# Two-layer graph kernel on one core: input products over all 128 rows, layer-two turns as 128x128 transposes

## The chip, the cores and the metric

One core of one Trainium2 chip runs the whole program, in float32. The time is that of one execution on the device in microseconds. TensorE multiplies and writes to PSUM, ScalarE and VectorE copy and calculate, SyncE's queue (SP) issues the loads, and ScalarE's queue issues the stores.

## What is computed

`x` is 8192 x 64, `adj` is 8192 x 8192, both weights are 64 x 64.

```python
def _L0_gnn_ref(x, adj, weight):
    agg = adj @ x
    return agg @ weight

def _L1_gnn_ref(g_data, g_adj, W):
    a = g_adj + jnp.eye(n)
    deg = a.sum(axis=1)
    dinv = jnp.where(deg > 0, deg ** (-0.5), 0.0)
    a_norm = dinv[:, None] * a * dinv[None, :]
    out = a_norm @ g_data
    return out @ W

x = _layernorm(x + _L0_gnn_ref(x, adj, L0_gnn_weight), axis=-1)
x = _layernorm(x + _L1_gnn_ref(x, adj, L1_gnn_W), axis=-1)
```

## The kernel before

The adjacency matrix is cut into 8 blocks of 1024 output rows, each of 32 chunks. A chunk is 256 source rows by 1024 output rows, 1 MB. SBUF has 17 slots for chunks (`slots`); the last two hold the transposed input `xT` at first, so that 15 are free at the start, and the two come free with the first use of a chunk. A load (line 324) waits until the chunk that had its slot has been used (`chunk_used`, counted by TensorE). All loads are issued in order by SP's queue; 340 of them, since 84 chunks are loaded a second time.

The program has these stages.

*Set-up.* The weights are folded with the centring of the layer norm into small matrices (lines 332 to 339), which ScalarE and VectorE copy to `from_x` and `from_agg` (lines 430 to 432, 507 to 511).

*Input products.* `xT` has the first 4096 columns of the transposed input on partitions 0 to 63 and the other 4096 on partitions 64 to 127. For each of 64 tiles of 128 rows, one product (line 353) has 64 rows and 128 columns of `xT` as the stationary operand and the 192 columns of `from_x` as the moving one, and gives three pieces: `y` (what layer one multiplies the adjacency by), `g` (the centred input) and the start of `z`. All tiles of the first half come first. Four tiles make a group, which fills two PSUM banks. Even groups are copied out by ScalarE (lines 438 to 440), odd ones by VectorE (lines 518 to 520), three copies each; TensorE waits for the copies of the group two before it.

*The stream.* TensorE goes through a list of steps that `make_plan` writes out. A use of a chunk for one layer is four products (line 377), two for each of two 128-row source tiles, side by side in two column halves of the array, each 512 columns wide. A use for both layers at once is four products over the whole array (line 364). A product of float32 operands is two instructions in the profile. Layer two of a block can use a chunk only when its source rows have gone through layer one (`z_ready`); this is why some chunks are used for both layers, some are kept in their slots, and some are loaded again.

*Turns.* When the sums of a layer for a block are complete, ScalarE copies them out of PSUM to `agg_sb` in two halves of 64 partitions (line 456; which half of the partitions comes first is `half_of`), two uses later in the plan TensorE turns them into rows, and VectorE adds them to `g` or `z`. For layer one a turn is also a product with `from_agg` (line 393, moving operand of 128 columns). For layer two it is a product with a 64 x 64 identity matrix (line 396, moving operand of 64 columns), four of 64 stationary rows from each half; the first four wait for the first half alone. VectorE scales and adds (lines 563, 571, 574). If the block is complete, the squares, sums and root of the layer norm follow on ScalarE and VectorE (lines 470 to 494, 582 to 587), and ScalarE issues the store (line 476) before it copies the sums of the next turn.

Of the kernel before, what the change touches and what calls it, by code (L numbers as in the profile page):

```python
# [44 lines left out]
P = 128  # L45
# [5 lines left out]
PAIRS = 3  # L51
# [3 lines left out]
X_LOADS = 4  # L55
COLS = 512
BLOCK = 2 * COLS
GROUP = 4
# [145 lines left out]
def two_layers(nc, adj_chunks, xT_halves, weights, consts, identity, out):  # L204
# [8 lines left out]
    GROUPS = TILES // GROUP  # L213
# [9 lines left out]
    with ExitStack() as ctx:  # L223
# [13 lines left out]
        ident = sb("ident", [P, D])  # L237
# [14 lines left out]
        w_sb, w1c, from_x = early[:, 0:2 * D], early[:, 2 * D:3 * D], early[:, 3 * D:6 * D]  # L252
        c_sb = squares[:].rearrange("p t d -> p (t d)")[:, 0:3 * D]
# [18 lines left out]
        x_ps = banks_ps[:, 2 * PAIRS - 2:].rearrange("p (g b) (k c) -> p g (b k) c", g=2, k=2)  # L272
# [3 lines left out]
        rows_ps = [turn_ps[:, a, 0:HT * D].rearrange("p (q d) -> p q d", d=D) for a in range(2)]  # L276
# [7 lines left out]
        consts_copied = sem("consts_copied")  # L284
        y_ones = sem("y_ones")
# [17 lines left out]
        dve_step = sem("dve_step")  # L303

# [22 lines left out]
        def _(pe):  # L327
# [18 lines left out]
            for q in range(GROUPS):  # L346
                if q % (GROUPS // 2) % (GROUPS // 2 // X_LOADS) == 0:
                    pe.wait_ge(x_loaded[q % (GROUPS // 2) // (GROUPS // 2 // X_LOADS)], 16)
                if q >= 2:
                    pe.wait_ge(x_copied[q % 2], q // 2)  # L350
                for k in range(GROUP):
                    a, col = divmod((q * GROUP + k) * P, N // 2)
                    mm = pe.matmul(x_ps[:, q % 2, k, 0:3 * D], xT[D * a:D * a + D, col:col + P],  # L353
                                   from_x[D * a:D * a + D, :], start=True, stop=True)
                mm.then_inc(x_products, 1)
# [27 lines left out]
            def turn(layer, n):  # L383

                for a in range(2):
                    pe.wait_ge(agg_copied, 2 * n + a + 1)
                    if n and a == 0:
                        pe.wait_ge(rows_read, n)
                    half = half_of(layer, a)
                    for q in range(HT):  # L390
                        part = agg_sb[half, q * P:(q + 1) * P]
                        if layer == 1:
                            mm = pe.matmul(tiles_ps[:, a * HT + q, :], part, from_agg[half, :],  # L393
                                           start=True, stop=True)
                        else:
                            mm = pe.matmul(rows_ps[a][:, q, :], part, ident[half, :],  # L396
                                           start=True, stop=True)
                    mm.then_inc(halves_turned, 1)
# [28 lines left out]
        def _(act):  # L427

            act.wait_ge(weights_loaded, 48)
            nc.scalar.copy(from_x[:, D:2 * D], cent)  # L430
            nc.scalar.copy(from_agg[:, 2 * D - 1:2 * D], ident[:, D - 1:D])
            nc.scalar.copy(from_agg[:, 0:D], expand).then_inc(consts_copied, 1)


            for q in range(0, GROUPS, 2):
                act.wait_ge(x_products, q + 1)
                rows = slice(q * GROUP, (q + 1) * GROUP)
                nc.scalar.copy(y[:, rows, 0:D - 1], x_ps[:, 0, :, 0:D - 1])
                nc.scalar.copy(g[:, rows, :], x_ps[:, 0, :, D:2 * D])
                nc.scalar.copy(z[:, rows, :], x_ps[:, 0, :, 2 * D:3 * D]).then_inc(x_copied[0], 1)  # L440
# [39 lines left out]
        def _(dve):  # L480
# [23 lines left out]
            v.memset(eps[:], EPS).then_inc(eps_set, 1)  # L504

            dve.wait_ge(folds_done, 1)
            v.tensor_copy(from_x[:, 0:D], fold_ps[:, 0:D])
            v.tensor_copy(w1c[:], fold_ps[:, D:2 * D]).then_inc(folds_copied, 1)
            dve.wait_ge(folds_done, 2)
            v.tensor_copy(from_x[:, 2 * D:3 * D], fold_ps[:, 2 * D:3 * D])  # L510
# [4 lines left out]
            for q in range(1, GROUPS, 2):  # L515
                dve.wait_ge(x_products, q + 1)
                rows = slice(q * GROUP, (q + 1) * GROUP)
                v.tensor_copy(y[:, rows, 0:D - 1], x_ps[:, 1, :, 0:D - 1])  # L518
                v.tensor_copy(g[:, rows, :], x_ps[:, 1, :, D:2 * D])
                v.tensor_copy(z[:, rows, :], x_ps[:, 1, :, 2 * D:3 * D]).then_inc(x_copied[1], 1)  # L520
# [5 lines left out]
            for n, (layer, b, final) in enumerate(turns):  # L526
# [33 lines left out]
                for a in range(2):  # L560
                    tiles = slice(a * HT, (a + 1) * HT)
                    dve.wait_ge(halves_turned, 2 * n + 1 + a)
                    scaled = v.tensor_tensor(mixed[:, tiles], rows_ps[a],  # L563
                                             over_features(db[:, tiles]), ALU.mult)
                    if a == 0:
                        link(scaled)
                    else:
                        scaled.then_inc(rows_read, 1)
                        dve.wait_ge(rows_read, n + 1)
                    if final:  # L570
                        v.tensor_tensor(mixed[:, tiles], mixed[:, tiles], gb[:, tiles], ALU.add  # L571
                                        ).then_inc(halves_mixed, 1)
                    else:
                        link(v.tensor_tensor(gb[:, tiles], mixed[:, tiles], gb[:, tiles], ALU.add))  # L574
# [52 lines left out]
```

## Time and profile before

| | before |
|---|---|
| median of 3 runs | 1005.35 us (1003.64 to 1006.11) |
| the profiled execution's own span | 1005.8 us |
| TensorE busy (ends are modelled) | 985.9 us, 98% |
| weight loads | 409.8 us, 41% |
| VectorE, ScalarE busy | 115.6 us, 60.0 us |
| moved from HBM | 358.81 MB, 359 GB/s over the span |

The profile is that of one execution on the one core. A group of instructions is named by the line of the code, the engine and the operation. Since matmuls are pipelined and their ends are modelled, the busy time of TensorE alone doesn't tell what it could do; the start of one instruction to the start of the next does. The chain of work that ended last is followed back from the end, at each step to what released it.

### The profile page before, as it was taken

The numbers are of one execution on the slowest core, as the hardware profiler recorded it, in microseconds if no ns is written. First come the engines' busy times: TensorE is split into PE (matmuls) and PEld (weight loads), VectorE is DVE, ScalarE is ACT, GpSimd is POOL, SyncE is SP. The second block draws the span as 40 slices with busy tenths as digits, with TensorE's granted clock in tenths as the row PEclk, the third lists the DMA queues.
The fourth block names the chain that finished last, engine by engine and source line by source line (L and its number), as shares of the span: only waits on it lengthen the run. The fifth ranks groups of instructions, "written<-read, shape, count | busy, mean of one in ns | idle before, by whom it ended". The sixth has DMA issues, their size and how long they took to land.

```text
span 1005.8 us, 8506 instructions
## 1 busy us (share of the span) xinstructions
PE 985.9 (98%) x3768; PEld 409.8 (41%) x3768; DVE 115.6 (11%) x318; ACT 60.0 (6%) x122; POOL 0.2 (0%) x4
## 2 busy tenths in 40 slices
PE   7999999999999999999999999999999999999996
PEld 7833323333333343434343343433334444333333
DVE  1200200200020020002000012000002000032233
ACT  1210100000000000000000010000000000011111
POOL 0000000000000000000000000000000000000000
PEclk9999999999999999999999999999999999999898
DMA  8889999999989969994999968999977999989991
GB/s 350 368 359 421 421 422 421 389 414 422 378 315 424 421 241 371 381 423 159 363 389 370 422 250 322 403 357 394 368 261 304 422 347 335 335 310 423 422 421 57
DMA packets 51156, 361.46 MB, mean 359 GB/s; under 512 B 5808, under 2 KB 6064, under 8 KB 7600
## 3 DMA queue, kind: packets, MB, share of 16 engines
q1 hardware_dynamic: 49968, 358.83, 89.8%
q10 hardware_dynamic: 1152, 2.10, 0.5%
q8 instruction: 29, 0.48, 0.2%
q14 instruction: 7, 0.06, 0.0%
HBM read 358.81 MB, written 2.10 MB: 359 GB/s over the span
## 4 chain that ended last, share of the span: by engine, by line
PE 92%; DMA 6%; DVE 1%; ACT 0%; issue 0%; SPq 0%; ACTq 0%; DVEq 0%
PE banks_ps L377 46%; PE banks_ps L364 38%; DMA slots<-adj_chunks 5%; PE banks_ps L353 4%; PE banks_ps L396 3%; PE banks_ps L393 1%; DMA slots<-xT_halves 1%; DVE mixed L571 0%; DVE g L587 0%; DVE mixed L563 0%; DVE sums L582 0%; ACT squares L470 0%; ACT agg_sb L456 0%; ACT root L473 0%; ACTq L476 0%
## 5 line engine op out<-in xcount | busy, mean ns | idle before, releaser
L377 PE MATMUL banks_ps<-slots,yzy 128*64 128x512 f32 x2320 | 514.3, 598 | 3.6 <-DMA slots<-adj_chunks 2.3
L364 PE MATMUL banks_ps<-slots,yzy 128*128 128x512 f32 x888 | 393.9, 598 | 0.5 <-DMA slots<-adj_chunks 0.5
L377 PEld LDWEIGHTS banks_ps<-slots,yzy 128*64 128x64 f32 x2320 | 164.0, 138 | 338.4 <-issue 329.7
L364 PEld LDWEIGHTS banks_ps<-slots,yzy 128*128 128x128 f32 x888 | 164.8, 190 | 220.3 <-issue 217.8
L456 ACT COPY agg_sb<-banks_ps 64x512 f32<-64x512 f32 x52 | 30.1, 579 | 789.6 <-PE banks_ps L377 774.3
L563 DVE TENSOR_TENSOR mixed<-banks_ps,dinv 128x256 f32<-128x256 f32 x36 | 15.2, 424 | 517.2 <-PE banks_ps L396 516.8
L532 DVE TENSOR_TENSOR g<-banks_ps,g 128x512 f32<-128x512 f32 x8 | 5.5, 692 | 319.2 <-PE banks_ps L393 319.2
L353 PE MATMUL banks_ps<-mixed,slots 64*128 64x192 f32 x128 | 40.3, 527 | 1.3 <-DMA slots<-xT_halves 1.3
L353 PEld LDWEIGHTS banks_ps<-mixed,slots 64*128 64x128 f32 x128 | 39.6, 333 | 1.7 <-DVE from_agg L511 1.5
L396 PEld LDWEIGHTS banks_ps<-ident,agg_sb 64*128 64x128 f32 x288 | 28.2, 197 | 17.8 <-issue 9.5
L396 PE MATMUL banks_ps<-ident,agg_sb 64*128 64x64 f32 x288 | 30.8, 289 | 3.2 <-ACT agg_sb L456 3.2
L393 PEld LDWEIGHTS banks_ps<-from_agg,agg_sb 64*128 64x128 f32 x128 | 12.1, 187 | 6.2 <-issue 6.2
L393 PE MATMUL banks_ps<-from_agg,agg_sb 64*128 64x128 f32 x128 | 13.7, 285 | 0.0
L461 ACT ACTIVATE squares<-g 128x512 f32<-128x512 f32 x8 | 5.0, 630 | 59.8 <-DVE g L532 59.8
L574 DVE TENSOR_TENSOR g<-mixed,g 128x256 f32<-128x256 f32 x20 | 8.5, 424 | 0.7
L470 ACT ACTIVATE squares<-mixed 128x256 f32<-128x256 f32 x16 | 6.7, 416 | 31.3 <-DVE mixed L571 31.3
L518 DVE COPY yzy<-banks_ps 128x252 f32<-128x252 f32 x8 | 3.4, 421 | 33.6 <-PE banks_ps L353 33.6
L571 DVE TENSOR_TENSOR mixed<-mixed,g 128x256 f32<-128x256 f32 x16 | 6.8, 425 | 0.5
L582 DVE TENSOR_REDUCE sums<-squares 128x4 f32<-128x256 f32 x16 | 6.7, 416 | 1.2 <-ACT squares L470 1.2
L557 DVE TENSOR_TENSOR g<-mixed,g 128x512 f32<-128x512 f32 x8 | 5.5, 692 | 0.3
L556 DVE TENSOR_TENSOR mixed<-yzy,dinv 128x512 f32<-128x512 f32 x8 | 5.5, 692 | 0.3
L552 DVE TENSOR_TENSOR yzy<-yzy,gain 128x512 f32<-128x512 f32 x8 | 5.5, 692 | 0.3
(48 smaller groups left out, 81.2 us busy)
## 6 DMA issues: line engine op xcount, KB each, us to landing
slots<-adj_chunks SPq DMA_DIRECT2D x340, 1024.0 KB, 10.1
slots<-xT_halves SPq DMA_DIRECT2D x4, 512.0 KB, 6.6
out<-g ACTq DMA_DIRECT2D x8, 256.0 KB, 7.3
squares<-consts SPq DMA_DIRECT2D x1, 96.0 KB, 2.0
mixed<-weights SPq DMA_DIRECT2D x1, 64.0 KB, 1.9
ident<-identity SPq DMA_DIRECT2D x1, 32.0 KB, 2.9
```

The costliest lines, as they stand in the source:

```text
L353: mm = pe.matmul(x_ps[:, q % 2, k, 0:3 * D], xT[D * a:D * a + D, col:col + P], from_x[D * a:D * a + D, :], start=True, stop=True)
L364: mm = pe.matmul(banks_ps[:, 2 * pair + a, :], yzy[:, c * CHUNK_TILES + k, a:a + 2, :].rearrange("p s d -> p (s d)"), slots[:, s, k, COLS ...
L377: mm = pe.matmul(banks_ps[column_tile, 2 * pair + a, :], stationary[:, c * CHUNK_TILES + k, :], slots[:, s, k, COLS * a:COLS * a + COLS], ...
L393: mm = pe.matmul(tiles_ps[:, a * HT + q, :], part, from_agg[half, :], start=True, stop=True)
L396: mm = pe.matmul(rows_ps[a][:, q, :], part, ident[half, :], start=True, stop=True)
L456: nc.scalar.copy(agg_sb[half, :], banks_ps[half, 2 * pairs[n] + a, :]).then_inc(agg_copied, 1)
L470: nc.scalar.activation(squares[:, tiles], mixed[:, tiles], ACT.Square).then_inc(halves_squared, 1)
L532: v.tensor_tensor(gb, tiles_ps[:, :, 0:D], gb, ALU.add).then_inc(rows_mixed, 1)
L563: scaled = v.tensor_tensor(mixed[:, tiles], rows_ps[a], over_features(db[:, tiles]), ALU.mult)
L571: v.tensor_tensor(mixed[:, tiles], mixed[:, tiles], gb[:, tiles], ALU.add).then_inc(halves_mixed, 1)
L574: link(v.tensor_tensor(gb[:, tiles], mixed[:, tiles], gb[:, tiles], ALU.add))
L582: v.reduce_sum(sums[:, tiles], squares[:, tiles], AX_X).then_inc(sums_ready, 1)
```

## The change

The input products now take both partition halves at once. The stationary operand is a 128 x 128 piece of `xT`, in which partitions 0 to 63 belong to one tile and 64 to 127 to another. `from_x` becomes block-diagonal with 384 columns: the upper rows have the old matrix in columns 0 to 191, the lower rows have it in columns 192 to 383, and the rest is zero (a new fill by VectorE ahead of the copies, which ScalarE waits for). One product then gives both tiles, and fills 384 of a bank's 512 columns; two of them make a group of four tiles. The copies have as many elements as before, but take two tiles from each half. The load of the identity grows from 32 to 64 KB, and `w1c` moves to other memory.

The turns of layer two become four transposes of 128 x 128, which wait for both halves of the sums and report both halves at once. All results stand in one bank; VectorE's two reads take every other 64 columns of it.

```diff
-GROUP = 4
+GROUP = 2
...
-    GROUPS = TILES // GROUP
+    GROUPS = TILES // 2 // GROUP
...
-        ident = sb("ident", [P, D])
+        ident = sb("ident", [P, P])
...
-        w_sb, w1c, from_x = early[:, 0:2 * D], early[:, 2 * D:3 * D], early[:, 3 * D:6 * D]
-        c_sb = squares[:].rearrange("p t d -> p (t d)")[:, 0:3 * D]
+        w_sb, from_x = early[:, 0:2 * D], early[:, 2 * D:8 * D]
+        early_too = squares[:].rearrange("p t d -> p (t d)")
+        c_sb, w1c = early_too[:, 0:3 * D], early_too[:, 3 * D:4 * D]
...
-        x_ps = banks_ps[:, 2 * PAIRS - 2:].rearrange("p (g b) (k c) -> p g (b k) c", g=2, k=2)
+        x_ps = banks_ps[:, 2 * PAIRS - 2:, 0:6 * D].rearrange(
+            "p (g k) (a s d) -> p g s a k d", g=2, a=2, s=3)
...
-        rows_ps = [turn_ps[:, a, 0:HT * D].rearrange("p (q d) -> p q d", d=D) for a in range(2)]
+        rows_ps = turn_ps[:, 0].rearrange("p (q a d) -> p a q d", a=2, d=D)
...
+        def in_halves(tensor, q):
+
+            return tensor.rearrange("p (a t) d -> p a t d", a=2)[:, :, q * GROUP:(q + 1) * GROUP]
...
             for q in range(GROUPS):
-                if q % (GROUPS // 2) % (GROUPS // 2 // X_LOADS) == 0:
-                    pe.wait_ge(x_loaded[q % (GROUPS // 2) // (GROUPS // 2 // X_LOADS)], 16)
+                if q % (GROUPS // X_LOADS) == 0:
+                    pe.wait_ge(x_loaded[q // (GROUPS // X_LOADS)], 16)
                 if q >= 2:
                     pe.wait_ge(x_copied[q % 2], q // 2)
                 for k in range(GROUP):
-                    a, col = divmod((q * GROUP + k) * P, N // 2)
-                    mm = pe.matmul(x_ps[:, q % 2, k, 0:3 * D], xT[D * a:D * a + D, col:col + P],
-                                   from_x[D * a:D * a + D, :], start=True, stop=True)
+                    col = (q * GROUP + k) * P
+                    mm = pe.matmul(banks_ps[:, 2 * PAIRS - 2 + q % 2 * GROUP + k, 0:6 * D],
+                                   xT[:, col:col + P], from_x, start=True, stop=True)
                 mm.then_inc(x_products, 1)
...
             def turn(layer, n):
 
+                if layer == 2:
+                    pe.wait_ge(agg_copied, 2 * n + 2)
+                    if n:
+                        pe.wait_ge(rows_read, n)
+                    for q in range(HT):
+                        mm = pe.transpose(turn_ps[:, 0, q * P:(q + 1) * P],
+                                          agg_sb[:, q * P:(q + 1) * P], ident[:])
+                    mm.then_inc(halves_turned, 2)
+                    return
                 for a in range(2):
...
-                        if layer == 1:
-                            mm = pe.matmul(tiles_ps[:, a * HT + q, :], part, from_agg[half, :],
-                                           start=True, stop=True)
-                        else:
-                            mm = pe.matmul(rows_ps[a][:, q, :], part, ident[half, :],
-                                           start=True, stop=True)
+                        mm = pe.matmul(tiles_ps[:, a * HT + q, :], part, from_agg[half, :],
+                                       start=True, stop=True)
...
             act.wait_ge(weights_loaded, 48)
-            nc.scalar.copy(from_x[:, D:2 * D], cent)
-            nc.scalar.copy(from_agg[:, 2 * D - 1:2 * D], ident[:, D - 1:D])
+            act.wait_ge(from_x_zero, 1)
+            for a in range(2):
+                half = slice(D * a, D * a + D)
+                nc.scalar.copy(from_x[half, (3 * a + 1) * D:(3 * a + 2) * D], cent[half])
+                nc.scalar.copy(from_agg[half, 2 * D - 1:2 * D],
+                               ident[half, D * a + D - 1:D * a + D])
...
-                nc.scalar.copy(y[:, rows, 0:D - 1], x_ps[:, 0, :, 0:D - 1])
-                nc.scalar.copy(g[:, rows, :], x_ps[:, 0, :, D:2 * D])
-                nc.scalar.copy(z[:, rows, :], x_ps[:, 0, :, 2 * D:3 * D]).then_inc(x_copied[0], 1)
+                nc.scalar.copy(in_halves(y[:, :, 0:D - 1], q), x_ps[:, 0, 0, :, :, 0:D - 1])
+                nc.scalar.copy(in_halves(g[:], q), x_ps[:, 0, 1])
+                nc.scalar.copy(in_halves(z, q), x_ps[:, 0, 2]).then_inc(x_copied[0], 1)
...
+            v.memset(from_x, 0.0).then_inc(from_x_zero, 1)
+            dve.wait_ge(from_x_zero, 1)
...
-            v.tensor_copy(from_x[:, 0:D], fold_ps[:, 0:D])
-            v.tensor_copy(w1c[:], fold_ps[:, D:2 * D]).then_inc(folds_copied, 1)
+            for a in range(2):
+                half = slice(D * a, D * a + D)
+                v.tensor_copy(from_x[half, 3 * a * D:(3 * a + 1) * D], fold_ps[half, 0:D])
+            v.tensor_copy(w1c, fold_ps[:, D:2 * D]).then_inc(folds_copied, 1)
...
-                    scaled = v.tensor_tensor(mixed[:, tiles], rows_ps[a],
+                    scaled = v.tensor_tensor(mixed[:, tiles], rows_ps[:, 1 - a],
```

VectorE's copies of the products (lines 518 to 520) and the second pair of folded matrices (line 510) are changed in the same way as those shown.

## Rows read from the trace of the kernel before

**Rows 1.** The page's first part: busy time, share and instructions of TensorE, weight loads, VectorE.
```profile
PE 985.9 (98%) x3768; PEld 409.8 (41%) x3768; DVE 115.6 (11%) x318; ACT 60.0 (6%) x122; POOL 0.2 (0%) x4
```

**Rows 2.** The chain that ended last, in time: start, length (us), what.
```profile
7.73 40.28 PE banks_ps L353 x128
...
49.23 59.95 PE banks_ps L377 x272
...
110.81 17.34 PE banks_ps L377 x80
128.17 22.50 DMA slots<-adj_chunks
...
152.90 27.59 DMA slots<-adj_chunks
...
180.52 7.13 PE banks_ps L364 x16
...
218.83 1.53 PE banks_ps L396 x16
```

**Rows 3.** Groups by line: operation, shapes, count | busy us, mean ns | idle before.
```profile
L396 PE MATMUL banks_ps<-ident,agg_sb 64*128 64x64 f32 x288 | 30.8, 289 | 3.2 <-ACT agg_sb L456 3.2
L396 PEld LDWEIGHTS banks_ps<-ident,agg_sb 64*128 64x128 f32 x288 | 28.2, 197 | 17.8 <-issue 9.5 <-ACT agg_sb L456 8.3
```

**Rows 4.** Timeline of the input products' copies: start, length (us), engine, line.
```profile
10.66 0.37 ACT L438 COPY yzy<-banks_ps 128x252 f32<-128x252 f32 x1 [5.66 <-PE banks_ps L353]
...
13.22 0.42 DVE L518 COPY yzy<-banks_ps 128x252 f32<-128x252 f32 x1 [6.40 <-PE banks_ps L353]
...
13.89 0.42 DVE L520 COPY yzy<-banks_ps 128x256 f32<-128x256 f32 x1
15.78 0.37 ACT L438 COPY yzy<-banks_ps 128x252 f32<-128x252 f32 x1 [4.20 <-PE banks_ps L353]
```

**Rows 5.** Timeline of the stream's weight loads in its first microseconds.
```profile
50.96 0.27 PEld L377 LDWEIGHTS banks_ps<-slots,yzy 128*64 128x64 f32 x2 [0.59 <-issue]
51.82 0.25 PEld L377 LDWEIGHTS banks_ps<-slots,yzy 128*64 128x64 f32 x2 [0.59 <-issue]
52.34 0.16 PEld L377 LDWEIGHTS banks_ps<-slots,yzy 128*64 128x64 f32 x2 [0.27 <-issue]
52.77 0.16 PEld L377 LDWEIGHTS banks_ps<-slots,yzy 128*64 128x64 f32 x2 [0.27 <-issue]
```

**Rows 6.** Stretches: length, busy us (count) by engine, granted clock, DMA share, GB/s.
```profile
12.00:46.00 34.00, 34.00 (x111) 33.77 (x111) 7.58 (x21) 6.04 (x20) 0.00 (x0) 1.00 1.01 422
46.00:56.00 10.00, 8.78 (x33) 4.01 (x33) 1.08 (x3) 4.01 (x3) 0.00 (x0) 1.00 0.34 125
56.00:180.00 124.00, 121.65 (x544) 42.74 (x540) 7.20 (x19) 3.29 (x5) 0.00 (x0) 1.00 1.01 422
187.00:925.00 738.00, 738.00 (x2674) 290.54 (x2672) 71.27 (x185) 27.30 (x52) 0.00 (x0) 1.00 0.91 356
```

**Rows 7.** Timeline around one layer-two turn.
```profile
213.73 1.18 ACT L456 COPY agg_sb<-banks_ps 64x512 f32<-64x512 f32 x2 [20.46 <-PE banks_ps L377]
218.76 1.47 PEld L396 LDWEIGHTS banks_ps<-ident,agg_sb 64*128 64x128 f32 x16 [0.81 <-issue]
...
219.97 0.42 DVE L563 TENSOR_TENSOR mixed<-banks_ps,dinv 128x256 f32<-128x256 f32 x1 [22.60 <-PE banks_ps L396]
220.29 0.65 PE L377 MATMUL banks_ps<-slots,yzy 128*64 128x512 f32 x2
```

**Rows 8.** Stretch of line 396 alone: products, weight loads (count), clock, DMA.
```profile
218.70:219.24 0.54, 0.48 (x4) 0.48 (x5) 1.00 0.97 410
```

**Rows 9.** Timeline of two turns that wait for ScalarE's copies.
```profile
931.31 1.18 ACT L456 COPY agg_sb<-banks_ps 64x512 f32<-64x512 f32 x2 [2.09 <-DVE g L587]
...
931.94 2.50 PE L396 MATMUL banks_ps<-ident,agg_sb 64*128 64x64 f32 x16 [1.56 <-ACT agg_sb L456]
...
997.01 2.57 PE L396 MATMUL banks_ps<-ident,agg_sb 64*128 64x64 f32 x16 [1.67 <-ACT agg_sb L456]
```

More of the change, by code:

```diff
@@ L284, in two_layers @@
         consts_copied = sem("consts_copied")
+        from_x_zero = sem("from_x_zero")
         y_ones = sem("y_ones")
@@ L436, in _ @@
                 act.wait_ge(x_products, q + 1)
-                rows = slice(q * GROUP, (q + 1) * GROUP)
-                nc.scalar.copy(y[:, rows, 0:D - 1], x_ps[:, 0, :, 0:D - 1])
-                nc.scalar.copy(g[:, rows, :], x_ps[:, 0, :, D:2 * D])
-                nc.scalar.copy(z[:, rows, :], x_ps[:, 0, :, 2 * D:3 * D]).then_inc(x_copied[0], 1)
+                nc.scalar.copy(in_halves(y[:, :, 0:D - 1], q), x_ps[:, 0, 0, :, :, 0:D - 1])
+                nc.scalar.copy(in_halves(g[:], q), x_ps[:, 0, 1])
+                nc.scalar.copy(in_halves(z, q), x_ps[:, 0, 2]).then_inc(x_copied[0], 1)
             for writer in x_copied:
@@ L504, in _ @@
             v.memset(eps[:], EPS).then_inc(eps_set, 1)
+            v.memset(from_x, 0.0).then_inc(from_x_zero, 1)
+            dve.wait_ge(from_x_zero, 1)
             dve.wait_ge(folds_done, 1)
-            v.tensor_copy(from_x[:, 0:D], fold_ps[:, 0:D])
-            v.tensor_copy(w1c[:], fold_ps[:, D:2 * D]).then_inc(folds_copied, 1)
+            for a in range(2):
+                half = slice(D * a, D * a + D)
+                v.tensor_copy(from_x[half, 3 * a * D:(3 * a + 1) * D], fold_ps[half, 0:D])
+            v.tensor_copy(w1c, fold_ps[:, D:2 * D]).then_inc(folds_copied, 1)
             dve.wait_ge(folds_done, 2)
-            v.tensor_copy(from_x[:, 2 * D:3 * D], fold_ps[:, 2 * D:3 * D])
+            for a in range(2):
+                half = slice(D * a, D * a + D)
+                v.tensor_copy(from_x[half, (3 * a + 2) * D:(3 * a + 3) * D],
+                              fold_ps[half, 2 * D:3 * D])
             v.tensor_copy(from_agg[:, D:2 * D - 1], fold_ps[:, 3 * D:4 * D - 1]
@@ L516, in _ @@
                 dve.wait_ge(x_products, q + 1)
[L517 to L520, printed above, removed]
+                v.tensor_copy(in_halves(y[:, :, 0:D - 1], q), x_ps[:, 1, 0, :, :, 0:D - 1])
+                v.tensor_copy(in_halves(g[:], q), x_ps[:, 1, 1])
+                v.tensor_copy(in_halves(z, q), x_ps[:, 1, 2]).then_inc(x_copied[1], 1)
             for reader in x_copied:
@@ L617 @@
     arrays = {"adj_chunks": adj_chunks, "xT_halves": np.ascontiguousarray(xT_halves),
-              "weights": weights, "consts": consts, "identity": both_halves(ident)}
+              "weights": weights, "consts": consts, "identity": np.eye(P, dtype=np.float32)}
     nc = bacc.Bacc("TRN2", target_bir_lowering=False, num_devices=1)
```

## Prediction

> **What bounds the kernel now.** The page's first part comes first: TensorE is busy for 98% of the span [rows 1], so only what shortens its stream, or the waits inside it, can move the end. The chain that ended last, read in order of time, says which waits those are [rows 2]. It is TensorE in the input products (line 353, 40.28 us from 7.73), TensorE in the adjacency stream from 49.23, then two pieces of loading (22.50 us ending at 150.67 and 27.59 us ending at 180.48), and from 180.52 TensorE again until the drains of the last blocks. So there are three stages. Up to about 128 us TensorE's own start sets the time; from there to 180 us the stream waits for adjacency chunks; after that the chain has no chunk load on it any more. TensorE is busy through all of 187 to 925 us [rows 6], and every microsecond taken out of its stream counts.
>
> The change touches two things: 128 product instructions [rows 2] (64 products, two instructions each), and 288 instructions for the layer-two turns [rows 3]. A turn has 16 of them (8 products), so there are 18 turns.
>
> **The input products.** Before: 40.28 / 128 = 0.315 us for 192 columns [rows 2], 1.64 ns a column. The copies are not what sets that: ScalarE starts on a group every 5.12 us (10.66 to 15.78), and VectorE is done with one in 1.09 us (13.22 to 14.31) [rows 4]. In the main stream a pair of instructions with 512 columns each, side by side in two column halves of the array, takes 17.34 / 40 = 0.434 us [rows 2], 0.85 ns a column. At the stream's start the weight loads stand 0.86 us apart (50.96 to 51.82), and from 52.34 on 0.43 us apart [rows 5]. One form at twice the pace: TensorE ran at 1.2 GHz up to about 52 us and at 2.4 GHz from there. The granted clock's column prints 1.00 already for 12 to 46 us [rows 6], but the column cost of the products there is that of the lower level, and I go by the cost. Ahead of the rise TensorE had worked 40 us without a gap on products that use 64 of the 128 rows and had stayed at the lower level; some 3 us of work on all 128 rows came before the rise.
>
> After: 32 products, 64 instructions of 384 columns each, over all rows. At 0.85 ns a column one takes 0.326 us, all of them 21 us; at 1.64 ns 0.63 us and 40 us. So half as many instructions with twice as many columns bring nothing by themselves; what they may bring is the clock. I take it that it rises in this stage some 3 us after its start, as in the main stream, since the work has the same form (all rows, no gaps at the low level). That adds 1.5 us to the 21. Then the copies come close: a bank pair is filled in 4 x 0.326 = 1.3 us, and VectorE's three copies (1.09 us) with some 0.3 us for two handovers make 2.7 us for two groups against 2.6 us of TensorE. Eight such rounds are 22 us. The stage would end near 8 + 22 + 1.5 = 31 to 32 us instead of 48.0, and the stream begin near 33 instead of 49.2. Setting up costs more than before (a fill of 384 columns, two more small copies on ScalarE and on VectorE, an identity of 64 KB on SP's queue ahead of x): each is 0.1 to 0.3 us, of which most lies under the x load that the products wait for now. At most 0.7 us; none of it reaches the end, for the reason that follows.
>
> The 16 us are not gained, since the stream then meets its loads. Loads run at 422 GB/s from 12 to 46 us and from 56 to 180 us; between them, 46 to 56 us, at 125 [rows 6]. That hole is the only place where they stood still: 15 free slots were full, and the two under x, like every further one, come free only when chunks are used. It is worth 10 x (1 - 125 / 422) = 7.0 us. With the stream starting near 33 us the first slots are free near 36 us, ten microseconds ahead of the last queued load, and loads run through. A chunk for one layer is 4 x 0.434 = 1.74 us of work, a load of 1.05 MB at 422 GB/s 2.49 us; with the 15th landed at 46 us the nth lands at 8.7 + 2.49 n, and work on it could begin at 33 + 1.74 (n - 1), so TensorE catches up at the 30th, near 83 us. It is then paced by them until the chunk that now lands at 180.48 us. It lands 7.0 us earlier, and everything behind it moves with it. So this part is worth 7.0 us, whether the stage ends at 31 or at 38 us; if it still ended near 48, it would be worth nothing.
>
> **The turns.** One turn shows it: the first weight load is at 218.76, the next stream instruction at 220.29, so 1.53 us [rows 2, 7]. The 16 loads start within 1.47 - 0.20 = 1.27 us (a load takes 0.20 us [rows 3]), and 0.26 us go by before the stream's next. In the first 0.54 us, where one half works alone, five loads start [rows 8]: 0.11 us each. After: four transposes. If each is one instruction at that pace, the turn is 3 x 0.11 + 0.26 = 0.59 us and saves 0.94. The trace has no transpose, so it is bounded from both sides: two instructions each, as for every product here, give 7 x 0.11 + 0.26 = 1.03 us, saving 0.5; the change of tiling gone where the neighbours use the whole array too could save up to 0.2 more. Neither end has a row; the nearest rows, the turns' own products, have two. I take one all the same, as a guess that words which are only moved need no second pass, and keep the other as a rival. The Trainium skill (Perfetto Trace Analysis, Optimizing Tensor Performance) says that transposes skip the arithmetic, which no run here shows yet.
>
> The new wait is for both halves of the sums, where the first was enough. Behind it on TensorE stands the whole stream. In the shown turn ScalarE was done with both at 214.91, 3.8 us ahead [rows 7], so nothing is lost there. It costs only where the turn already waits for ScalarE, which the chain shows at 931.94 and 997.01 [rows 9]. There ScalarE's first copy follows the normalisation of the block before, and the second half is 0.6 us later. Five turns belong to these two drains, the two shown and those just before them. VectorE gets its first half at 3 x 0.11 + about 0.35 = 0.7 us after the start instead of 1.21 [rows 7], so the copies are 0.5 us earlier, and the wait for the second eats that. The turn itself, 2.5 us at the lower level [rows 9], becomes four instructions of 0.22 us and their 0.35 us. I put 1.25 us of gain to the first three together and 0.75 to the last two.
> Thirteen other turns x 0.94 = 12.2; with the drains 14.2 us. None of it is lost to loads, since no chunk wait stands on the chain after 180 us.
>
> **Sum.** 1005.8 us (the profiled span) - 7.0 - 14.2 = 984.6; the runs' median, 1005.35, is 0.45 lower, so 984.1, rounded 984.0 us.
>
> **Rivals.** *The clock stays low in the input products.* For it: 40 us of unbroken work did not raise it before, and half of what moves in the new operand is zeros. Against it: the rise 3 us into work on all rows. The stage would last 64 x 0.63 = 40 us, the first gain is zero: 984 + 7 = 991 us. The Trainium skill (TensorE: Matmul & The Clock Gate, Part 1) has the clock start throttled and activity release it. Read plainly, that would have put the stage before at 2.4 GHz after its first microseconds, some 21 us instead of 40; the trace disagrees, and the measured stage decides.
>
> *A transpose is two instructions.* Thirteen turns save 0.5 instead of 0.94, and in the drains the later start takes back about 1.3: 6.5 - 1.3 = 5.2 in place of 14.2, so 993 us. Here the change would do only half of what it says.
>
> *Transposes don't overlap.* A small product of these turns takes 0.29 us from its start to its end and one starts every 0.11 [rows 3, 8]. Four at 0.29 us are 1.16 + 0.26 = 1.42 us, 0.11 saved: 13 x 0.11 = 1.4, nothing in the drains, so 1005.35 - 7 - 1.4 = 997 us. The Trainium skill (TensorE: Matmul & The Clock Gate, Part 4: PE-mode transpose) gives some 275 ns for one transpose in a kernel. As a step from one to the next that is this rival, estimated at 997 us too; as a length it agrees with the row's 0.29.
>
> *Slower than before:* the same without overlap, with two instructions each: 8 x 0.29 + 0.26 = 2.58 us, 1.05 more than now, x 18 = 19 us against 7 gained: 1017 us. It decides from a turn of 1.53 + 7 / 18 = 1.92 us. Against it: the products of the turns do overlap.
>
> *The clock falls while loads pace the stream.* From some 83 to 173 us TensorE would, at most chunks, idle 0.75 us in each 2.49. Against it: it waited so near 150 and 180 us and kept the pace. A fall that lasts as long as the slow start of the stream (49.2 to 52.3 [rows 2, 5]) costs half of it, 1.5 us, if it comes so late that the stream has no reserve left; two of them give 987 us.
>
> **Chances.** Forecast 0.68; clock low in the products 0.10; two instructions 0.10; no overlap 0.04; the fall 0.05; slower 0.03. The forecast's own range is 981 (0.2 more a turn) to 987. The range of 980 to 993 takes in the first three. A measurement tells about 0.3% (3 us) from no change. All cases but the last lie below that, and mixed ones (low clock with two instructions, 1000 us) nearly touch it: faster 0.94, same 0.03, slower 0.03.
>
> **What will show it.** The products' line: 64 instructions with some 0.33 us between them and the stream starting near 33 us; a start near 49 is the first rival. The hole in the loads at 46 to 56 us gone, loading on the chain from some 83 us, and the last piece of it ending near 173. Turns: 72 instructions (144 is the second rival) and 0.6 us from the first weight load to the stream. Wrong would be loads that pause elsewhere, or a chunk wait late in the run where the faster turns use up the reserve.

## The result and the profile after

| | before | after |
|---|---|---|
| median of the timed runs, us | 1005.64 (1003.64 to 1006.11) | 982.70 (981.74 to 983.60) |
| span of the profiled execution, us | 1005.8 | 980.1 |

The ratio is 0.9774, with a 95% interval of 0.9757 to 0.9791: 22.9 us less. The forecast was 984.0 us (980 to 993).

The page's first part of the kernel after answers [rows 1]:

```profile
PE 948.2 (97%) x3488; PEld 361.0 (37%) x3488; DVE 116.4 (12%) x321; ACT 60.5 (6%) x124; POOL 0.2 (0%) x4
```

TensorE still bounds the kernel, with 280 instructions fewer: 64 in the products, 216 in the turns. The chain that ended last, in order of time (start, length in us, what), answers [rows 2] and [rows 9]:

```profile
7.63 24.04 PE banks_ps L360 x64
...
32.90 17.42 PE banks_ps L384 x81
50.32 28.77 DMA slots<-adj_chunks
...
145.85 27.82 DMA slots<-adj_chunks
173.68 0.04 issue
...
212.03 0.59 PE banks_ps L397 x4
...
399.36 0.44 PE banks_ps L397 x4
399.80 10.30 PE banks_ps L371 x24
...
580.12 0.59 PE banks_ps L397 x4
580.70 6.87 PE banks_ps L371 x16
...
900.23 0.60 PE banks_ps L397 x4
...
914.23 0.66 PE banks_ps L397 x4
914.89 13.88 PE banks_ps L384 x64
928.77 0.59 PE banks_ps L397 x4
...
965.32 0.60 PE banks_ps L397 x4
```

The products (now line 360) end at 7.63 + 24.04 = 31.67 and the stream begins at 32.90, 16.3 us earlier than in [rows 2]. But loading stands on the chain from 50 us on, and its last piece ends at 173.68 where it ended at 180.48: 6.8 us earlier. The rest comes from turns (now line 397, x4 in place of x16). The stretches show the loads (from and to, length, busy us and count of TensorE, weight loads, VectorE, ScalarE, GpSimd, granted clock, DMA share, GB/s):

```profile
46.00:56.00 10.00, 10.00 (x48) 3.98 (x46) 0.00 (x0) 0.00 (x0) 0.00 (x0) 1.00 1.01 420
56.00:173.00 117.00, 106.97 (x462) 35.15 (x458) 7.19 (x19) 3.29 (x5) 0.00 (x0) 1.00 1.01 421
68.00:73.00 5.00, 5.00 (x26) 2.06 (x24) 0.00 (x0) 0.00 (x0) 0.00 (x0) 1.00 1.02 423
73.00:78.00 5.00, 4.45 (x23) 1.15 (x19) 0.00 (x0) 0.00 (x0) 0.00 (x0) 1.00 1.02 423
```

The hole of 125 GB/s between 46 and 56 us [rows 6] is closed. TensorE is full until 73 us and has gaps from there: it has caught up with the loads.

What came of what, by points of the chain. The first column holds the row of before, in its own chain `918.26 1.53 PE banks_ps L396 x16`, `950.84 1.53 PE banks_ps L396 x16` and `990.22 1.05 PE banks_ps L396 x11`:

| point | before | after | earlier by | this step |
|---|---|---|---|---|
| last chunk load on the chain ends | 180.48 | 173.68 | 6.80 | 6.8 |
| 11th turn starts, so ten turns lie between | 918.26 | 900.23 | 18.03 | 11.2 |
| the turn after the first drain | 950.84 | 928.77 | 22.07 | 4.0 |
| the last turn but one | 990.22 | 965.32 | 24.90 | 2.8 |
| end of the span | 1005.8 | 980.1 | 25.7 | 0.8 |

Part of the last steps is the clock's and not the turns'. In before the granted clock is at the lower of its two levels between 932.7 and 939.4 us, and in the execution after it is not:

```profile
932.70:939.40 6.70, 6.70 (x24) 3.02 (x24) 4.01 (x12) 1.13 (x3) 0.00 (x0) 0.50 1.02 426
```

The same 64 instructions take 13.88 us here and 16.40 in before (chain: `934.44 16.40 PE banks_ps L377 x64`), which is 2.5 us. The turn ahead of them took 2.50 us in before; the kernel with the new products and the old turns (next section) has the same turn in 1.76 us, with 1.00 granted up to 926.2 us. That is another 0.7. From the last turn but one to the end it is 15.6 us in before, 15.0 in that kernel and 14.8 here: before's last turn lies at the lower level (0.50 from 997.8 to 999.6 us), that kernel's does not (1.00 from 988.6 to 990.4), so some 0.55 of this 0.8 us are the clock's as well. Without it the steps are 6.8 + 11.2 + 0.8 + 2.8 + 0.25 = 21.9 us.

The medians differ by 22.9 us and the two spans by 25.7. A run's time is some 1.8 us above the span of its core (981.87 us for the 980.1 here), so before's median belongs to a span near 1003.9, and its profiled execution, with a mean granted clock of 0.992, was some 2 us longer than that. Runs with a mean granted clock of 0.997 took 1003.68, 1003.90 and 1004.35 us with the kernel before (beside the first experiments) and 981.74 and 981.87 after the change: 22 us apart, which is what the steps give without the clock.

### The profile page after: what moved, and what is told of

Read it like the earlier page. It is cut to its first block, busy times and chain, and to the rows that moved or that the text cites. A ratio compares the mean times of both kernels' runs of the same rounds, so it can differ in the third digit from the quotient of the medians.

```text
span 980.1 us, 7949 instructions
## 1 busy us (share of the span) xinstructions
PE 948.2 (97%) x3488; PEld 361.0 (37%) x3488; DVE 116.4 (12%) x321; ACT 60.5 (6%) x124; POOL 0.2 (0%) x4
## 4 chain that ended last, share of the span: by engine, by line
PE 85%; DMA 12%; DVE 1%; ACT 1%; issue 0%; SPq 0%; ACTq 0%; DVEq 0%
PE banks_ps L384 42%; PE banks_ps L371 39%; DMA slots<-adj_chunks 11%; PE banks_ps L360 2%; PE banks_ps L408 1%; PE banks_ps L397 1%; DMA slots<-xT_halves 1%; ACT agg_sb L471 0%; DVE mixed L592 0%; DVE mixed L584 0%; DVE g L608 0%; DVE sums L603 0%; ACT squares L485 0%; ACT root L488 0%; ACTq L491 0%
## 5 line engine op out<-in xcount | busy, mean ns | idle before, releaser
L384 PE MATMUL banks_ps<-slots,yzy 128*64 128x512 f32 x2320 | 513.6, 595 | 11.2 <-DMA slots<-adj_chunks 10.0
L584 DVE TENSOR_TENSOR mixed<-banks_ps,dinv 128x256 f32<-128x256 f32 x36 | 15.2, 423 | 501.7 <-PE banks_ps L397 501.4
L360 PE MATMUL banks_ps<-mixed,slots 128*128 128x384 f32 x64 | 24.0, 535 | 1.7 <-DMA slots<-xT_halves 1.7
L397 PE MATMUL banks_ps<-ident,agg_sb 128*128 128x128 f32 x72 | 11.6, 283 | 6.6 <-ACT agg_sb L471 6.6
L360 PEld LDWEIGHTS banks_ps<-mixed,slots 128*128 128x128 f32 x64 | 12.5, 206 | 12.8 <-DVE yzy L541 3.5
L397 PEld LDWEIGHTS banks_ps<-ident,agg_sb 128*128 128x128 f32 x72 | 7.9, 140 | 20.3 <-ACT agg_sb L471 12.5
L608 DVE TENSOR_TENSOR g<-mixed,rb 128x512 f32<-128x512 f32 x8 | 5.5, 691 | 0.3
```

What stands on the lines that cost most here:

```text
L360: mm = pe.matmul(banks_ps[:, 2 * PAIRS - 2 + q % 2 * GROUP + k, 0:6 * D], xT[:, col:col + P], from_x, start=True, stop=True)
L384: mm = pe.matmul(banks_ps[column_tile, 2 * pair + a, :], stationary[:, c * CHUNK_TILES + k, :], slots[:, s, k, COLS * a:COLS * a + COLS], ...
L397: mm = pe.transpose(turn_ps[:, 0, q * P:(q + 1) * P], agg_sb[:, q * P:(q + 1) * P], ident[:])
L584: scaled = v.tensor_tensor(mixed[:, tiles], rows_ps[:, 1 - a], over_features(db[:, tiles]), ALU.mult)
```

## The experiments

All ratios are to the kernel before, run on the same chip. The theory was: the products are worth the hole in the loads and no more; the turns are worth about 1 us each. The rivals: the whole 16 us of the stage count, the clock has nothing to do with it, a transpose is worth no more than a product.

**The two parts apart.** The first kernel has the new products and the old turns:

```diff
-                if layer == 2:
-                    pe.wait_ge(agg_copied, 2 * n + 2)
...
-                        mm = pe.transpose(turn_ps[:, 0, q * P:(q + 1) * P],
-                                          agg_sb[:, q * P:(q + 1) * P], ident[:])
...
+                        if layer == 1:
+                            mm = pe.matmul(tiles_ps[:, a * HT + q, :], part, from_agg[half, :],
+                                           start=True, stop=True)
+                        else:
+                            mm = pe.matmul(rows_ps[a][:, q, :], part, ident[half, half],
+                                           start=True, stop=True)
```

> The new input products with the old turns of layer two (64 rows, 16 instructions). If the products are worth the hole in the loads and no more, this is 6.8 to 7.0 us below the kernel before (ratio near 0.993), with the stream starting near 33 us, no pause of the loads at 46 to 56 us, and the last chunk on the chain landing near 173.7 us. The rival, that each microsecond of the products counts, says 16 us (0.984). The old turns should take 1.53 us each as before. The granted clock in the drains near the end should fall as before if that has to do with the old turns.

The second has the products of before (`GROUP = 4`, 64 rows each) and only the turns of the change.

```diff
+                if layer == 2:
+                    pe.wait_ge(agg_copied, 2 * n + 2)
...
+                        mm = pe.transpose(turn_ps[:, 0, q * P:(q + 1) * P],
+                                          agg_sb[:, q * P:(q + 1) * P], ident[:])
```

> The old input products with the new transposes. If the two parts simply add, this is the rest of the difference: 15 to 19 us below the kernel before (ratio 0.981 to 0.985). The products' stage still ends at 48 us and the loads still pause at 46 to 56 us; a turn takes 0.6 us between column-tiled neighbours and 0.4 between full-array ones. If the gain of the changed kernel came mostly from the earlier start of the stream, this would be under 8 us.

Products only: 999.13 us, ratio 0.9938 (0.9919 to 0.9957), 6.5 us less. Turns only: 990.48 us, 0.9854 (0.9837 to 0.9870), 15.2 us less. The chain of the first:

```profile
7.95 23.95 PE banks_ps L360 x64
...
33.13 17.42 PE banks_ps L384 x81
...
146.20 27.59 DMA slots<-adj_chunks
...
212.14 1.53 PE banks_ps L403 x16
...
925.26 1.76 PE banks_ps L403 x15
927.02 15.47 PE banks_ps L384 x64
...
981.87 1.05 PE banks_ps L403 x11
```

and of the second:

```profile
7.20 40.27 PE banks_ps L353 x128
...
152.80 27.63 DMA slots<-adj_chunks
...
218.77 0.59 PE banks_ps L390 x4
```

Each has one mark of the change and one of before: the loads end near 173.8 with turns of 1.53 us, or at 180.4 with turns of 0.59 us. The parts add up to 21.7 of 22.9 us; what is missing lies within the intervals, so they hardly touch each other. The clock falls in the first drain of both: the 64 instructions that take 13.88 us without a fall take 15.47 with the old turns and 15.09 with the new ones, so the fall does not belong to the old turns.

**How much of the products' time counts.** Products are done again, so that the stage gets longer and nothing else changes; first a quarter of them:

```diff
-                for k in range(GROUP):
+                for k in ((0, 1, 1) if q % 2 else (0, 1)):
```

> The changed kernel, with one of the two products of each odd group issued twice (8 more products, 5.2 us of TensorE at 2.4 GHz; the results are the same). The stage ends near 37 us, still ahead of the 46 us at which the loads queued at the start are through. If the loads pace the stream from some 75 us to 174 us, the whole takes as long as the changed kernel (982.7 us, within 1 us). If TensorE's start is what counts, it takes 5 us longer (988).

Then all:

```diff
-                for k in range(GROUP):
+                for k in (0, 0, 1, 1):
```

> The changed kernel with every product issued twice (32 more products, 21 us of TensorE at 2.4 GHz; the results are the same). The stage ends near 52 us and the stream starts near 53, some 4 us later than in the kernel before. The loads then pause again, from 46 to some 58 us. By the theory of the hole the time is 982.7 + 7 + 4 = 993 to 995 us; if the start of the stream counted as such it would be 982.7 + 21 = 1004.

The first took 982.84 us, 0.9776 (0.9762 to 0.9791), against 982.70 and 0.9774 for the change: 4.8 us more ahead of the stream cost nothing. The second took 992.13 us, 0.9871 (0.9856 to 0.9885): 9.4 us more for 19.2 us of work; 993 to 995 us were expected. The chain of the first, and then that of the second with its stretch of the hole in a fence of its own:

```profile
37.70 42.05 PE banks_ps L384 x195
...
145.95 27.57 DMA slots<-adj_chunks
...
173.56 7.13 PE banks_ps L371 x16
```

```profile
52.11 58.59 PE banks_ps L384 x272
...
154.56 27.61 DMA slots<-adj_chunks
...
182.21 7.13 PE banks_ps L371 x16
```

```profile
46.00:56.00 10.00, 8.78 (x35) 4.16 (x35) 1.93 (x6) 4.53 (x4) 0.00 (x0) 1.00 0.19 61
```

With a stream start at 37.70 the last load still ends at 173.5. With one at 52.11 the hole is back, at 61 GB/s, and the end of the loads goes to 182.2, which is 8.5 us later and most of the 9.4; at 61 GB/s the hole is worth 10 x (1 - 61 / 422) = 8.6. What counts of this stage is only how long the loads stand still behind it.

**What raised the clock.** In the change three things differ at once: all 128 rows are in use, an instruction has 384 columns, and half of the moving operand is zeros. This kernel keeps the 64-row products of before (128 instructions, 192 columns, no zeros) but lets neighbours take the two row halves in turn, into different banks. It has the new turns.

```diff
-                    col = (q * GROUP + k) * P
-                    mm = pe.matmul(banks_ps[:, 2 * PAIRS - 2 + q % 2 * GROUP + k, 0:6 * D],
-                                   xT[:, col:col + P], from_x, start=True, stop=True)
+                    a, col = k % 2, (q * GROUP // 2 + k // 2) * P
+                    mm = pe.matmul(x_ps[:, q % 2, a, k // 2], xT[D * a:D * a + D, col:col + P],
+                                   from_x[D * a:D * a + D, :], start=True, stop=True)
```

> The new turns, and input products of 64 rows as before (128 instructions, 192 columns), but tile by tile from the two row halves in turn, each half into a bank of its own. Nothing moves zeros here. If it is the use of all 128 rows that goes with the rise of the clock, the two halves work side by side and the clock rises some 4 us into the stage: the products' stage ends near 32 us and the time is that of the changed kernel (983 us). If instructions of 64 rows keep the clock at 1.2 GHz whatever stands beside them, a pair takes 0.32 us, the 64 pairs 20.5 us and the granted clock's records start only in the stream; if the halves don't work side by side, the stage takes 40 us and the time is that with the old products, 987 to 990 us.

It stands beside a second run of the change on the same chip, to which this kernel and the next two are compared:

> The changed kernel itself, beside those that follow on the same chip: 982.7 us (0.977 of the kernel before).

The alternating products took 984.01 us, 0.9792 (0.9779 to 0.9806), the change 983.29 us, 0.9783 (0.9770 to 0.9796). The timeline of TensorE with the alternating products (start, length, engine, line, operation, count, idle before and what ended it):

```profile
7.24 3.77 PE L359 MATMUL banks_ps<-mixed,slots 64*128 64x192 f32 x24 [1.69 <-DMA slots<-xT_halves]
...
13.45 1.57 PE L359 MATMUL banks_ps<-mixed,slots 64*128 64x192 f32 x16 [0.41 <-DVE yzy L532]
...
26.12 4.08 PE L383 MATMUL banks_ps<-slots,yzy 128*64 128x512 f32 x18 [1.23 <-issue]
```

The first 24 go at 3.77 / 24 = 0.157 us each: two at a time at about the pace of before, 0.315 us [rows 2]. Later 16 take 1.57 us, 0.098 each, and wait for VectorE's copies. So the rise came here too, without full-row instructions and without zeros; what is common to both and not there before is that both row halves work at the same time. That this is what raises the clock is read from these three kernels and not tested further. The Trainium skill (TensorE: Matmul & The Clock Gate, Part 3: Packing small matmuls) says that products in different row groups run concurrently; the 0.157 us agree. The stream starts 6.8 us earlier than after the change, and nothing is gained: the loads pace it, as with the longer stage above.

**What a transpose is.** The four transposes are replaced by four products with the same identity, of the same shapes:

```diff
-                        mm = pe.transpose(turn_ps[:, 0, q * P:(q + 1) * P],
-                                          agg_sb[:, q * P:(q + 1) * P], ident[:])
+                        mm = pe.matmul(turn_ps[:, 0, q * P:(q + 1) * P],
+                                       agg_sb[:, q * P:(q + 1) * P], ident[:], start=True, stop=True)
```

> The changed kernel with the 128x128 turns of layer two as ordinary products with the identity instead of transposes. If a transpose is one instruction where a product is two, this has 144 instructions of line 397 instead of 72, a turn takes 0.44 us more (1.03 us), and 18 of them 7 to 8 us: 990 us. If the gain lay in the 128 rows and not in the transpose, the time stays at 983.

It took 993.30 us, 0.9884 (0.9871 to 0.9898), 10.0 us over the change on the same chip, where 7 to 8 were expected. The groups by line (operation, shapes, count | busy us, mean ns | idle before), after the change and here:

```profile
L397 PE MATMUL banks_ps<-ident,agg_sb 128*128 128x128 f32 x72 | 11.6, 283 | 6.6 <-ACT agg_sb L471 6.6
```

```profile
L397 PE MATMUL banks_ps<-ident,agg_sb 128*128 128x128 f32 x144 | 21.2, 292 | 6.6 <-ACT agg_sb L472 6.6
```

72 against 144: a transpose is one instruction where an f32 product is two. The mean length is the same, so the count decides. On the chain of this kernel a turn between neighbours in column halves is 1.09 us (0.59 after the change), one between full-array neighbours 0.89 (0.44), the last one 1.91 (0.67); 18 times 0.5 us is 9. The last turn can't be set against the 0.67, since it lies at the lower level of the clock; in the second run of the change, where it does too, it takes 1.13. The spans of these two executions, 991.1 and 982.0 us, are 9.1 apart, so the last 0.9 of the 10.0 us between the medians lies within the intervals. The Trainium skill (Perfetto Trace Analysis, Optimizing Tensor Performance) asks for transposes rather than products with an identity, since they skip the arithmetic. The 10.0 us agree with the advice; what the rows show of the reason is one instruction in place of two.

**What the new wait costs.** In the turns that follow another block's normalisation directly, VectorE makes the second half's copy while ScalarE makes the first (the loop is ScalarE's, the lines at the end are VectorE's):

```diff
+        def shared(n):
...
+            return n > 0 and turns[n][0] == 2 and turns[n - 1][2]
...
-                for a in range(2):
+                for a in range(1 if shared(n) else 2):
...
+                if shared(n):
+                    dve.wait_ge(chunk_used, uses_by_end[n])
+                    dve.wait_ge(halves_turned, 2 * n)
+                    half = half_of(2, 1)
+                    v.tensor_copy(agg_sb[half, :], banks_ps[half, 2 * pairs[n] + 1, :]
+                                  ).then_inc(agg_copied, 1)
```

> The changed kernel, with the second half of the sums copied by VectorE instead of ScalarE in the turns of layer two that follow a completed block, where TensorE waits for both copies (three places: near 907, 914 and 972 us). Each copy takes 0.58 us, so each of these waits should be some 0.6 us shorter. The last chunk had landed only 0.6 us ahead of its use, so of the first two 0.6 us in all can be kept, and 0.6 of the last: 1.2 us faster (0.1%), if the loads don't move. If the wait for both copies costs nothing, there is no change.

It took 980.73 us, 0.9759 (0.9745 to 0.9772), 2.6 us less than the change on the same chip, twice what was expected. The timelines of one such turn, after the change and here:

```profile
905.98 1.18 ACT L471 COPY agg_sb<-banks_ps 64x512 f32<-64x512 f32 x2 [2.14 <-DVE g L608]
...
907.22 0.66 PE L397 MATMUL banks_ps<-ident,agg_sb 128*128 128x128 f32 x4 [1.10 <-ACT agg_sb L471]
```

```profile
905.24 0.68 DVE L589 COPY agg_sb<-banks_ps 64x512 f32<-64x512 f32 x1
...
905.70 0.58 ACT L475 COPY agg_sb<-banks_ps 64x512 f32<-64x512 f32 x1 [2.13 <-DVE g L618]
...
906.34 0.66 PE L401 MATMUL banks_ps<-ident,agg_sb 128*128 128x128 f32 x4 [0.48 <-ACT agg_sb L475]
```

From the turn before it (900.23 and 899.96) that is 6.99 and 6.38 us. The wait for the second half does cost about 0.6 us, at each of three turns: some 1.9 of the 2.6 us. What is left is within the intervals; in the traces some 0.5 of it is the clock's, as the last turn takes 1.13 us at the lower level in the second run of the change and 0.67 here. The expectation had capped the gain by the last chunk loads; that cap wasn't there.

**Layer one's turns.** They keep the products of 64 rows. The loop of a turn is turned round, so that neighbours take the two row halves in turn:

```diff
-                for a in range(2):
-                    pe.wait_ge(agg_copied, 2 * n + a + 1)
...
-                    for q in range(HT):
+                pe.wait_ge(agg_copied, 2 * n + 2)
...
+                for q in range(HT):
+                    for a in range(2):
+                        half = half_of(layer, a)
```

> The changed kernel, with the eight products of a layer-one turn taken from the two row halves in turn (the halves write different banks), after both halves of the sums are there. If products of 64 rows in different halves run side by side, as the input products did when their halves alternated, a turn takes some 0.9 us between the stream's instructions instead of 1.64. Of the eight turns the first lies where loads pace the stream, and the last (near 873 us) is followed by loads at full rate up to the end with 0.6 us to spare: six count, 4 to 4.5 us (979 us, ratio 0.974). If the reserve of the loads at the end does not bind, it is 5 us. If they don't run side by side, no change (983).

It took 979.15 us, 0.9729 (0.9712 to 0.9746). This kernel and the next ran on another chip than the change, so what compares them is the distance to before on the chip of each: 1005.96 - 979.15 = 26.8 us here and 1005.51 - 983.29 = 22.2 for the second run of the change, 4.6 us more. One turn, after the change and here, on the chains:

```profile
266.53 1.64 PE banks_ps L408 x16
```

```profile
266.25 1.09 PE banks_ps L408 x16
```

That is 1.09 us where some 0.9 were expected. The first of the eight turns, near 98 us, lies where the loads pace the stream; 0.55 us at each of the seven behind it is 3.9. The chains bear this out: from the first of the seven (180.85 and 181.12) to the next turn of layer two behind the last (900.23 and 896.67) it is 719.38 us after the change and 715.55 here, 3.8 less. The expectation had put down six, since it took the last for lost to the loads; it is not.

**Both together**, the last two edits in one kernel:

> The alternating layer-one turns together with the second copy on VectorE in the drains. If the two gains are of different places, 983.3 - 4.2 - 2.5 = 976 to 977 us (ratio 0.971 to 0.972). If the loads at the end are the next bound, part of the sum is missing: 978 to 979 us, and TensorE waits for chunks in the last stretch, 940 to 965 us.

It took 976.31 us, 0.9709 (0.9690 to 0.9728): 29.7 us less than before on this chip, where the change has 22.2 on its own: 7.4 us more, and the two parts give 4.6 + 2.6 = 7.2. It beats both kernels. Its view of waits shows one wait for a chunk behind 187 us (us in total, times, longest), at 962.8 us:

```profile
PEld banks_ps L388 <- DMA slots<-adj_chunks: 0.7, 1, 0.7
```

So the loads hold TensorE up once near the end, and the two parts still add up.

## Why the prediction was right, and where its terms were off

- *What bounds the kernel, and in which stages*: as put. TensorE 97%, loads on the chain until 173.7 us, none behind it.
- *The products' clock*: the stage is 24.04 us long (22 + 1.5 put) and ends at 31.67 (31 to 32 put). The weight loads show the rise, the first of these lines standing 0.64 us from the next and the third holding four loads in 0.94 us:

```profile
10.33 0.33 PEld L360 LDWEIGHTS banks_ps<-mixed,slots 128*128 128x128 f32 x1 [0.31 <-issue]
10.97 0.33 PEld L360 LDWEIGHTS banks_ps<-mixed,slots 128*128 128x128 f32 x1 [0.31 <-issue]
...
13.72 0.94 PEld L360 LDWEIGHTS banks_ps<-mixed,slots 128*128 128x128 f32 x4 [0.50 <-DVE yzy L541]
```

  It comes some 4 us after the stage's start, where 3 were put, and from there the copies pace it: VectorE starts a group every 2.73 us (12.59, 15.32, 18.05), and 2.7 were put.
- *The gain of the products*: 7.0 us put, 6.8 on the chain, 6.5 in the kernel with this part alone. That the end of the stage doesn't matter over a stretch is shown at 26.1, 32.9 and 37.7 us for the start of the stream. TensorE caught up between 73 and 78 us, not near 83, so the 30th chunk was some three or four too late; the sum doesn't hang on it. The gain of 6.8 us is the loads' alone: the stream starts 16.3 us earlier and 9.5 of them are waited away again.
- *Setting up*: "at most 0.7 us" more was put. The first product starts at 7.63 against 7.73, so nothing was added. The larger identity was charged as a cost; its load is in fact the quicker one (last section).
- *A turn*: 0.59 us put and 0.59 measured between neighbours in column halves, one instruction for a transpose, 0.94 saved. The term that was mis-sized is the turn between full-array neighbours, put at the same 0.94 with "up to 0.2 more". Four of the first ten turns on the chain are of that kind: 0.44 us, and the stream of 24 behind it takes 10.30 us, where before it took 10.50. That is (1.53 - 0.44) + 0.20 = 1.29 us, so 0.35 more. Two more, at 580.12 and 732.60, stand between the two kinds: the turn is 0.59 us, and the stream of 16 behind it takes 6.87 us in place of 7.06. So the ten come to 10 x 0.94 + 4 x 0.35 + 2 x 0.19 = 11.2, as by the chain's points. They were put at 9.4. The Trainium skill (TensorEngine Tiling (Array Packing), Key Properties) has TensorE drain when the mode of tiling changes; the rows agree: without such a change the turn is 0.15 us shorter and the stream behind it 0.20.
- *The drains*: 2.0 us put, 1.25 and 0.75. Without the clock's part they are 0.8 and 0.25, so this term was put at twice its size. It counted the saving from the turns of 2.5 us in [rows 9]; some 0.7 and 0.55 us of these were the clock's and not the turns' own. That the wait for the second half costs there what the earlier start brings was put as 0.5 against 0.6; the kernel with VectorE's copy shows some 0.6 us a turn.
- *The sum*: 7.0 + 14.2 = 21.2 us put; by the trace, without the clock's part, 6.8 + 15.1 = 21.9. The ten turns were put 1.8 us too low and the drains 0.95 too high, so that the sum comes so close is in part luck. The base mixed two measures too: the profiled span of 1005.8 us was set against the median run as if they were the same length, and the 1.8 us between span and time were hidden by an execution that was some 2 us longer than the median's.
- *The rivals*: a clock that stays low fell with the rise at 12 us; two instructions for a transpose was built (993.3 us; 993 was put, with turns of 1.03 us where 1.09 and 0.89 were measured, so the last digit is luck); transposes without overlap, and with it the slower case, fell with 0.59 us a turn; a clock that falls while loads pace the stream isn't seen, with 1.00 granted from 56 to 173 us. The Trainium skill (TensorE: Matmul & The Clock Gate, Part 4: PE-mode transpose) gives some 275 ns for a transpose: that agrees with the 283 ns of one here, but four of them have their weight loads done within 0.42 us, some 0.1 apart, so as the price of each it would be too high:

```profile
211.95 0.42 PEld L397 LDWEIGHTS banks_ps<-ident,agg_sb 128*128 128x128 f32 x4 [0.81 <-issue]
```

- *The chunk wait late in the run*, named as what would make the prediction wrong, is there once, with 0.3 us.

**Left open.** What makes the clock fall in the first drain. Of the twelve profiled executions ten show it, with old turns and with new ones; the first run of the change and the last kernel are the two that do not. The 64 instructions behind the turn take 13.88 us without a fall, 15.58 in the second run of the change and 16.40 in before. The first and the second run of the change, without and with a fall, have the same gap of 2.77 us ahead of the turn; before had idled 1.56 us [rows 9]:

```profile
914.23 0.66 PE L397 MATMUL banks_ps<-ident,agg_sb 128*128 128x128 f32 x4 [2.77 <-ACT agg_sb L471]
```

So the gap alone doesn't tell. The fall is worth 1.7 us in the second run of the change and, with the turn, some 3.2 in before; it wasn't tried further.

## What to carry to other kernels

A stage ahead of a stream that is paced by its loads is worth the time for which the loads stand still behind it, not its own length: look for the stretch in which the GB/s fall, and expect that much. Products that used half of the rows cost twice here, once by their rows and once by a clock that stayed low for the 40 us for which they ran alone; letting neighbours alternate between the row halves helped as well as a block-diagonal operand, and needs no zeros. Where a product with an identity only moves words in f32, a transpose is half of the instructions.

## What the runs showed of the hardware that was not expected

- 40.28 us of unbroken products on 64 rows left TensorE at the pace of 1.2 GHz [rows 2], and products of the same form that alternated between the row halves got to that of 2.4 GHz within 6 us of the stage's start (0.098 us each, two at a time, from 13.45 us on).
- The smaller load was the slower one. The page's list of DMA issues has, before and after (KB, us to landing):

```profile
ident<-identity SPq DMA_DIRECT2D x1, 32.0 KB, 2.9
```

```profile
ident<-identity SPq DMA_DIRECT2D x1, 64.0 KB, 2.0
```

  The first has 256 bytes in each of the 128 rows, the second 512. The Trainium skill (DMA: Bandwidth & Descriptors, Specifications) puts the least size for the line rate at 512 bytes, with a read and a write back below it; the two rows agree, and in the ten other profiled executions with the larger identity it took 1.8 to 2.4 us.
- Two of TensorE's 64-row f32 products at once on two row halves cost little more than one: 0.157 us for each of the first 24 against 0.315 us alone, for the most part at the same clock, and a turn of 16 in 1.09 us in place of 1.64.
